# The order of loads and stores on the sync queue in the first section of a fused state-space and MLP kernel

### What does this kernel compute?

```python
h = _layernorm(x) * (1 + ca) + sa                 # sa, ca, ga, sb, cb, gb from silu(c) @ wmod
proj = _layernorm(h, g, b) @ W_in + b_in
u, res = jnp.split(proj, 2, axis=-1)              # 2048 channels each
u = silu(causal_conv4(u) + conv_b)
dt, Bm, Cm = jnp.split(u @ W_x, [64, 80], axis=-1)
delta = softplus(dt @ W_dt + b_dt)
def step(h, inp):                                 # over 4096 tokens, 16 states per channel
    u_t, dt_t, B_t, C_t = inp
    h = exp(dt_t[:, :, None] * A) * h + (dt_t * u_t)[:, :, None] * B_t[:, None, :]
    return h, einsum('bdn,bn->bd', h, C_t)
y = (scan(step) + u * D) * silu(res)
x = x + ga * (y @ W_out + b_out + h)              # h: the input of this block
h = _layernorm(x) * (1 + cb) + sb
x = x + gb * quantized_mlp(h)                     # 8-bit, 1024 -> 4096 -> 1024
```

### What does the change do?

Of the B and C loads of the first chunk (8 pairs), four pairs instead of two are issued ahead of the early `rd` steps, and the other four in turns 0, 2, 4 and 6 of the loop instead of right behind those steps. The four u stores move from ahead of the loop to turns 10, 14, 18 and 22. The gate row of groups 0 to 4 is loaded in the second turn of the following group, as before; that of groups 5 to 15 in turn n = 10 of the group itself. The table BESIDE also gives the last ten scans of the first chunk one step each of what comes next (`in` 3), and spreads the steps before over 222 scans instead of 232.

```diff
--- before.py
+++ after.py
@@ -49,6 +49,7 @@
 RD_AT = {q: _i for _i, q in enumerate(RD_FILLS)}
 RD_LOAD = [max(5, RD_AT["r", _j] - 5, RD_AT["r", _j - 3] + 1 if _j >= 3 else 0) for _j in range(G)]
 RD_EARLY = 4
+GATE_LATE = 5
 
 STEPS = {"mod": 32, "in": 108, "out": 106, "rd": 38}
 
@@ -81,13 +82,16 @@
 
 SLOW, SLOW_STEPS = 24, 14
 FIRST_STEPS = STEPS["rd"] - RD_EARLY + 2 * STEPS["in"]
+NEXT_STEPS = 10
 BESIDE = []
 for _u in range(SLOW):
     BESIDE.append(share(FRONT[:SLOW_STEPS], SLOW, _u))
-for _u in range(GU - SLOW):
-    BESIDE.append(share(FRONT[SLOW_STEPS:FIRST_STEPS], GU - SLOW, _u))
+for _u in range(GU - SLOW - NEXT_STEPS):
+    BESIDE.append(share(FRONT[SLOW_STEPS:FIRST_STEPS], GU - SLOW - NEXT_STEPS, _u))
+for _u in range(NEXT_STEPS):
+    BESIDE.append([FRONT[FIRST_STEPS + _u]])
 for _u in range(3 * GU):
-    BESIDE.append(share(FRONT[FIRST_STEPS:], 3 * GU, _u))
+    BESIDE.append(share(FRONT[FIRST_STEPS + NEXT_STEPS:], 3 * GU, _u))
 for _u in range(BACK_FIRST - 4 * GU):
     BESIDE.append([])
 for _u in range(NU - BACK_FIRST):
@@ -617,23 +621,25 @@
         before_scan()
         sp.wait_ge(s_tapst, 32)
         sp.wait_ge(s_bcst, 32)
-        for q in range(2):
+        for q in range(4):
             load_B(0, q)
             load_C(0, q)
         for p, i in EARLY:
             bg(p, i)
-        for q in range(2, 8):
-            load_B(0, q)
-            load_C(0, q)
-        for q in range(4):
-            store_u(q)
         for u in range(NU + 8):
             j, n = divmod(u, NS)
             c, g = divmod(j, G)
             if n == 5 and 2 <= j + 1 < NCH * G:
                 load_g(j + 1)
-            if n == 1 and 1 <= j <= G:
+            if u in (0, 2, 4, 6):
+                load_B(0, 4 + u // 2)
+                load_C(0, 4 + u // 2)
+            if u in (10, 14, 18, 22):
+                store_u((u - 10) // 4)
+            if n == 1 and 1 <= j <= GATE_LATE:
                 load_gate(j - 1)
+            if n == 10 and GATE_LATE <= j < G:
+                load_gate(j)
             if n == 6 and j >= 1:
                 cc, gg = divmod(j - 1, G)
                 sp.wait_ge(s_yg, j)
```

### Where does the old version spend its time?

How to read it: one execution, slowest core, us unless ns; L and a number is a source line. 1 busy time by engine, 2 the same in 40 slices (tenths; PEclk the granted TensorE clock), 3 DMA queues, 4 the chain that set the end, 5 groups by cost and what they waited for, 6 DMA issues and landing times.

```text
span 4065.3 us, 54115 instructions; the slowest of 8 cores (4023.5 to 4065.3 us)
## 1 busy us (share of the span) xinstructions
PE 2788.6 (69%) x11536; PEld 1071.3 (26%) x11536; DVE 3511.7 (86%) x3357; ACT 2597.4 (64%) x3451; POOL 2661.2 (65%) x2399
## 2 busy tenths in 40 slices
PE   6357658366375357466598786957579687796969
PEld 2112213022031113022233232413124233342424
DVE  4469889789999899899999999999999999999920
ACT  3577877667768566767574756665766484766733
POOL 1357666566767776667687887876778787666610
PEclk9677778588596579588799898979789898897989
DMA  9754465644355745623445353633435446354545
GB/s 169 143 148 141 146 163 171 174 147 146 128 172 155 154 134 155 190 94 110 150 130 192 99 169 127 224 107 109 137 117 158 154 126 199 111 155 140 158 140 159
DMA packets 252574, 599.68 MB, mean 148 GB/s; under 512 B 23360, under 2 KB 126368, under 8 KB 244064
## 3 DMA queue, kind: packets, MB, share of 16 engines
q1 hardware_dynamic: 239248, 566.13, 44.5%
q0 software_dynamic: 13008, 30.09, 5.0%
HBM read 498.03 MB, written 140.77 MB: 157 GB/s over the span
## 4 chain that ended last, share of the span: by engine, by line
issue 28%; PE 27%; DVE 21%; ACT 12%; DMA 7%; SPq 2%; POOL 2%; DVEq 1%; ACTq 0%; POOLq 0%
DVE b_h L1294 12%; PE ps_w L1524 10%; DVE r_bt L1261 5%; ACT ps_dA L960 5%; PE ps_w L1498 3%; PE ps_w L1538 3%; PE ps_y L1567 3%; PE ps_w L1453 2%; DMA r_w<-wout_bf 2%; PE ps_w L1447 2%; POOL r_tmp L1649 2%; DMA b_u<-xs 1%; ACT b_u L862 1%; ACT r_yg L977 1%; DMA g_hbm<-b_u 1%
## 5 line engine op out<-in xcount | busy, mean ns | idle before, releaser
L1649 POOL TENSOR_TENSOR r_tmp<-b_h,b_C 128x1024 bf16<-128x1024 f32 (+1 forms) x1280 | 2224.0, 1738 | 917.9 <-DVE r_bt L1261 844.9
L1294 DVE TENSOR_TENSOR_SCAN b_h<-ps_dA,st_h,r_bt 128x1024 f32<-128x1024 f32 (+1 forms) x1280 | 2453.6, 1917 | 87.8 <-ACT ps_dA L960 67.0
L960 ACT ACTIVATE ps_dA<-r_g,c_pack 128x1024 f32<-128x1024 bf16 (+1 forms) x1280 | 1206.3, 944 | 673.8 <-DVE b_h L1294 673.2
L1567 PE MATMUL ps_y<-r_tmp,c_eye 128*128 128x512 bf16 x2048 | 787.2, 455 | 753.8 <-POOL r_tmp L1649 602.9
L1261 DVE TENSOR_TENSOR r_bt<-r_g,b_B 128x1024 bf16<-128x1024 bf16 (+1 forms) x1280 | 758.8, 593 | 7.0 <-DMA b_B<-bc_hbm 6.7
L1645 POOL COPY st_h<-b_h 128x1 f32<-128x1 f32 x1024 | 391.6, 382 | 215.3 <-DVE b_h L1294 90.6
L1567 PEld LDWEIGHTS ps_y<-r_tmp,c_eye 128*128 128x128 bf16 x2048 | 183.3, 102 | 1204.5 <-issue 1095.1
L1524 PE MATMUL ps_w<-b_t,r_w 128*128 128x512 bf16 x2048 | 485.7, 387 | 19.8 <-ACT b_t L905 17.6
L1538 PE MATMUL ps_w<-b_u,r_w 128*128 128x512 bf16 x2048 | 472.7, 380 | 0.2
L1524 PEld LDWEIGHTS ps_w<-b_t,r_w 128*128 128x128 bf16 x2048 | 203.2, 100 | 274.5 <-issue 44.3
L1447 PE MATMUL ps_w<-b_u,r_w 128*128 128x512 bf16 x896 | 227.9, 400 | 58.9 <-DVE b_s L1162 55.9
(11 more groups left out here) (177 smaller groups left out, 2586.0 us busy)
## 6 DMA issues: line engine op xcount, KB each, us to landing
r_w<-win_bf SPq DMA_DIRECT2D x112, 640.0 KB, 4.8
r_w<-w1q_bf SPq DMA_DIRECT2D x128, 512.0 KB, 3.7
r_w<-w2q_bf SPq DMA_DIRECT2D x128, 512.0 KB, 4.0
r_g<-g_hbm SPq DMA_DIRECT2D x48, 1024.0 KB, 6.0
g_hbm<-b_u SPq DMA_DIRECT2D x128, 256.0 KB, 2.8
r_w<-wout_bf SPq DMA_DIRECT2D x64, 512.0 KB, 4.2
b_u<-xs SPq DMA_DIRECT2D x32, 512.0 KB, 9.0
g_hbm<-b_u SPq DMA_DIRECT2D x32, 512.0 KB, 4.2
```

The costliest lines, as they stand in the source:

```text
L960: act.activation(decay_tile(u), r_g[j % 2][:, 0:LENGTH[c]], AF.Exp, scale=c_A[:, g * NS + n:g * NS + n + 1]).then_inc(s_dA, 1)
L1294: dve.tensor_tensor_scan(r_h[u % 3][:, 0:t], decay_tile(u), r_bt[u % 3][:, 0:t], st_h[:, col:col + 1], op0=OP.mult, op1=OP.add).then_inc(s ...
L1567: mm = pe.matmul(ps_y[:, hh * 512:(hh + 1) * 512], c_eye[:], r_tmp[v % 4][:, hh * 512:(hh + 1) * 512], start=(n == 0), stop=False)
L1649: pool.tensor_tensor(r_tmp[v % 4][:, 0:t], r_h[v % 3][:, 0:t], b_C16[:, o:o + t], OP.mult).then_inc(s_tmp, 1)
```

### What were the times without the change?

| | before |
|---|---|
| time, median of 3 runs | 4070.31 us (4069.2 to 4225.79) |
| the profiled execution, its own time | 4066.85 us |
| its span, slowest core (core 3) | 4065.3 us |
| spans of the 8 cores | 4023.5 to 4065.3 us |
| granted TensorE clock, mean of a core | 0.813 to 0.817 |
| VectorE busy | 3511.7 us (86%) |
| TensorE busy | 2788.6 us (69%) |
| GpSimd busy | 2661.2 us (65%) |
| ScalarE busy | 2597.4 us (64%) |
| moved by the transfer engines | 599.68 MB, mean 148 GB/s |

### What did the forecast say?

The prediction took VectorE to bound the kernel; 20 us net at the start of the scans and 12 us at the end of the first section sum to 32 us, so 4070 less 32 is 4038 us, range 4015 to 4064.

### Faster or slower?

The kernel now needs 0.52% more time.

The kernel became slower: 4094.61 us at the median of six runs against 4068.93 us before. Some runs of every kernel here fall into a slower state of the chip, so the ratios, and the medians from here on, are those of the other runs: 4088.3 against 4068.7 us, a ratio of 1.0052 with a 95% interval of 1.0036 to 1.0067. Forecast were 4038 us in a range of 4015 to 4064.

What follows compares the result with a forecast made beforehand.

Steps and rivals of the forecast that it cites:

- The bound: Whole kernel: VectorE bounds it, busy 3511.7 of 4065.3 us, so time it stands still early should mostly be saved.
- The start: Start of the scans: VectorE's wait for ScalarE, itself waiting for a delta store, shrinks; 20 us net saved.
- 26 us less 6: Start of the scans: delta store leaving at 131 instead of 157.11 us saves 26 us, 6 us given back.
- the 6 us given back: Start of the scans: allowance of 6 us because the other loads and the u stores still need their time.
- the strongest way to the other side: Transfer engines full, not badly ordered: no gain at the start, x load delays B and C loads about 10 us; 4080 us.
- The end of the first section: End of the first section: half of VectorE's 23.5 us of waits for gate row and stores saved, 12 us.
- The gate row's 10.0 us: End of the first section: loading the last gate row mid-group should remove most of VectorE's 10.0 us wait.
- the 13.5 us for stores of delta times u: End of the first section: VectorE's 13.5 us wait for these stores, counted with the gate row's wait at half.
- Ending the second projection ten scans earlier: End of the first section: takes its stores away from the next chunk's B and C loads, but puts an x load there.

### Why was the prediction wrong?

The forecast was 32 us faster, and the kernel is about 21 us slower (0.52% of 4069 us). The main cause is the new table of background steps, which puts 236 steps of other work beside 222 scans instead of 232 and pulls ten more forward; the sum had no cost for it. With the table alone, and every transfer where it was, the kernel took 1.0091 times as long as before (1.0062 to 1.012); with the transfers moved and the old table it took 0.9964 times as long (0.9927 to 1.0). Below, scan n is the n-th scan instruction on VectorE, and lengths between scans are means of the eight cores.

**The bound was right, its consequence too short.** The forecast said that VectorE bounds the kernel, so that time it stands still early is saved at the end. Its busy time hardly changed, 3511.7 and 3510.2 us. But then whatever makes it wait anywhere else costs as surely, and that was asked only of the two places read.

**The start: 20 us forecast, 8 us measured.** The forecast let the first delta store leave at 131 us instead of 157.11, to save 26 us less 6. On core 3 it left at 129.60 us and landed at 135.7 instead of 165.0, so this much was right. The step that failed is the price of the transfers put behind it, the 6 us given back. The next delta store left at 138.86 us and landed at 163.6, and ScalarE waited 9.63 us for it, with VectorE behind; as the mean of the cores that second store landed at 160.8 us, 1.0 us earlier than before. The stretch from scan 8 to 16 shrank only from 45.7 to 37.3 us, so some 18 of the 26 us were given back. The transfer engines were 0.86 busy there and stayed at 0.87. With eight casts of weights, which GpSimd issues, taken out of these turns, scans 8 to 12 fell from 30.2 to 18.4 us: much of the wait that was left was their load. But scans 16 to 48 then took 113.1 us instead of 96.8, and nothing was won in all. The forecast had named this, full transfer engines, as the strongest way to the other side, and it held in part.

**The end of the first section: 12 us forecast, nothing measured.** The gate row's 10.0 us and the 13.5 us for stores of delta times u did go on core 3. The step that failed is the one from a wait removed to time won. In their place VectorE waits for decays, since ScalarE waits 14.21 us for x with the decays behind it. This wait was there before, 11.79 us long and hidden under the gate row's. With the transfers moved and the old table scans 240 to 288 took 171.9 us, against 170.5 before. With x loaded early and its users ten scans later, ScalarE waited 13.16 us for a piece of weights instead. In the kernel before, the transfer engines were 0.88 and 0.80 busy in the two halves of the stretch from 711 to 770 us, so there was little room for an order in which nobody waits; whether less traffic there would shorten it was not tried.

**What the sum left out.** Ending the second projection ten scans earlier was counted only as a gain, with nothing for the steps it packs: 14 scans carry two steps instead of 4. From scan 48 to 288 VectorE's idle time rose from 60.9 to 76.8 us. With the transfers moved it was 62.2 us under the old table and 76.3 us with the steps packed and the last ten scans left empty, so the packing alone brings nearly all of it. Of these 14 us, 6 come before scan 256 and 8 behind it, where VectorE waits 20.4 us for decays instead of 12.2; ScalarE's wait for x there was 17.1 to 21.0 us on the eight cores, against 9.1 to 14.3. Then come 4.2 us of work moved up from later. With the steps packed and the last ten scans empty the whole kernel took 1.0021 times as long as before; with the third section's first ten steps in them, as in the change, 1.0052 times.

**Where the work moved up was not given back.** Ten steps fewer fall to the 768 scans of the middle. VectorE's work from scan 288 to 1024 fell by 4.6 us, but the stretch did not shrink: it took 2543.0 us, against 2537.6 before. The 5.4 us themselves are no more than kernels with one and the same table of the middle differ by, 2536.1 to 2542.0. On core 5 VectorE waits longer there for TensorE in the output projection (first before, then after; from 850 to 3390 us):

```profile
DVE b_x L1223 <- PE ps_w L1498: 20.0, 12, 4.0
```

```profile
DVE b_x L1229 <- PE ps_w L1504: 33.3, 13, 6.8
```

As the mean of the cores this wait is 21.7 us before and 32.1 after, 33.3 with the table alone and 31.8 with the casts later; in the three other kernels with the old table of the middle it is 19.1 to 21.8. The new table puts nearly every step of the middle beside an earlier scan than before. Such a shift can cost by itself: with the steps moved up by at most one place, and only an x load less, the stretch took 18 us longer than without.

**What stays open.** Why denser steps cost VectorE just these waits is not settled. That the second steps stand beside matmul steps is not the reason: all 14 placed beside the normalizations left 75.9 us of idle time. But packing the steps also moves each beside an earlier scan, and no kernel here did the one without the other. Nor is it known which alignment of steps and scans in the middle makes VectorE wait for TensorE.

### What carries over to other kernels?

Where several engines walk one table of steps beside a full engine, the table is part of the schedule: moving transfers and redrawing the table are two changes, to be measured apart, and making one stretch denser needs a term of its own in the sum.

Before crediting the removal of a wait, look for what the other engines wait for under it, and at how busy the transfer engines are. At 0.86 busy, an earlier issue brought its own transfer home 29 us earlier on core 3, but the wait went over to the next one, and 8 of 20 us were won.

One core is a poor witness where cores differ by 50 us. The same numbered instruction on all of them, averaged, is a better one: from scan 16 to 48 the seven kernels with the casts in their old place took 96.0 to 96.8 us. Over the whole program even the mean differs between executions of one kernel: 4039.8 to 4054.5 us in eleven of the kernel before.

### What was not expected of the hardware?

The issue of a transfer can itself be slow, and that the transfer engines are full is not enough for it: with the change on core 3 the same kind of 256 KB weight load held the sync queue for 9.55 us at 143.50 us, with the engines 0.95 busy, and for 0.32 us at 182.28 us, with the engines 0.93 busy from 175 to 185 us. What differed is how many earlier transfers of the sync queue had not landed: eight and two. On all eight cores none of 5794 issues with at most one such transfer took over 2 us, and 83 of 1286 with five or more did.

From the start of the last scan to the end all cores took 186 to 188 us before. In the profiled execution of the change six did so too, but cores 0 and 1 took 206 and 200 us, with the same matmuls. Core 1 from its last scan on, first before, then after:

```profile
3854.00:4041.00 187.00, 149.42 (x668) 66.18 (x668) 18.79 (x23) 65.35 (x89) 2.35 (x3) 0.91 0.49 153
```

```profile
3896.00:4097.00 201.00, 163.00 (x668) 69.22 (x668) 19.57 (x24) 66.20 (x89) 3.14 (x3) 0.83 0.46 143
```

TensorE's mean granted clock, as a share of its upper level of 2.4 GHz (the lower is 1.2), fell from 0.91 to 0.83, and its busy time for 668 matmuls rose from 149.42 to 163.00 us. With the table alone the same two cores lost 17 and 19 us between scans 1100 and 1279; with the casts issued later, under the same table, no core did. Whether the table has a part in it is open. It adds 4.1 of the 27.0 us to the mean of the cores, and up to 20 us to a core's span.
